# Rows of B kept in memory by adapter and row; two chunks of pair 0 copied out ahead of N4's low part

## What was changed

The scratch tensor is laid out by adapter, row and then part (high, low), instead of adapter, part, row; the store's destination becomes one dimension of 128 rows instead of 8 by 16. The host side repeats each column of A next to itself to match. The load of the scalings is issued ahead of three loads of x. ScalarE issues two of the four loads of B11, makes a copy of the identity, and issues the other two. In pair 1 VectorE copies chunks Z12 and Z21 of pair 0 right after N4 is formed and around the sum of Z11, and does the low part of Z11 before the low part of N4 (w_low(6)); ScalarE does x_high(6) after z_high of Z11.

```diff
--- before.py
+++ after.py
@@ -72,7 +72,7 @@
         scal = sb("scal", [P, 1], F32)
         cond_sb = sb("cond_sb", [1, B], I32)
         adapter_sb = sb("adapter_sb", [1, B], I32)
-        b_scratch = nc.dram_tensor("b_scratch", (NA, 2, R, 3 * HALF), F32).ap()
+        b_scratch = nc.dram_tensor("b_scratch", (NA, R, 2, 3 * HALF), F32).ap()
 
 
         b_raw = arena[:, 0:1024]
@@ -184,7 +184,7 @@
                                  ).then_inc(a_loaded, 16)
 
             def load_b(adapters, j):
-                rows = b_scratch[bass.ds(adapters[j], 1), :, :, j * HALF:j * HALF + O].rearrange("a v r o -> (a v r) o")
+                rows = b_scratch[bass.ds(adapters[j], 1), :, :, j * HALF:j * HALF + O].rearrange("a r v o -> (a r v) o")
                 for g in range(4):
                     sp.dma_start(b_sel[j][32 * g:32 * (g + 1), :].bitcast(F32), rows).then_inc(b_sel_loaded[j], 16)
 
@@ -210,10 +210,10 @@
             load_x0(0)
             sp.dma_start(adapter_sb[:, :], adapter).then_inc(idx_loaded, 16)
             sp.dma_start(cond_sb[:, :], cond).then_inc(idx_loaded, 16)
+            sp.dma_start(scal[:, :], scalings).then_inc(scal_loaded, 16)
             load_x0(1)
             load_x0(2)
             load_x0(3)
-            sp.dma_start(scal[:, :], scalings).then_inc(scal_loaded, 16)
             sp.dma_start(b_raw, b_t).then_inc(b_loaded, 16)
             load_w(B21[:, 0:1024], KH, 2, 0, b21_loaded[0])
             load_w(B21[:, 1024:2048], KH + 2, 2, 0, b21_loaded[1])
@@ -228,11 +228,10 @@
             sp.wait_ge(xa_done, 1)
             load_x(1, 0)
             for c in range(3):
-                hi, lo = b_parts(c)
-                sp.wait_ge(b_hi_ready, c + 1)
-                sp.dma_start(b_scratch[:, 0, :, c * HALF:(c + 1) * HALF], hi.bitcast(F32)).then_inc(b_saved, 16)
-                sp.wait_ge(b_lo_ready, c + 1)
-                sp.dma_start(b_scratch[:, 1, :, c * HALF:(c + 1) * HALF], lo.bitcast(F32)).then_inc(b_saved, 16)
+                for v, ready in enumerate((b_hi_ready, b_lo_ready)):
+                    sp.wait_ge(ready, c + 1)
+                    sp.dma_start(b_scratch[:, :, v, c * HALF:(c + 1) * HALF].rearrange("a r o -> (a r) o"),
+                                 b_parts(c)[v].bitcast(F32)).then_inc(b_saved, 16)
             sp.wait_ge(b_saved, 96)
             load_b(adapters, 0)
             load_b(adapters, 1)
@@ -543,9 +542,17 @@
                     act.wait_ge(final_done, 4 * p)
                 nc.scalar.copy(wc_hi[:, :, :], wc_raw[:, :, :]).then_inc(wc_hi_ready, 1)
 
-            for k in range(KH):
+            def load_b11(k):
                 act.dma_start(B11[:, HALF * k:HALF * (k + 1)], w_t[k * P:(k + 1) * P, 0:HALF]
                               ).then_inc(b11_loaded[k], 16)
+
+            load_b11(0)
+            load_b11(1)
+
+            act.wait_ge(ident_ready, 1)
+            nc.scalar.copy(m1[:, 0:P], ident[:, :])
+            load_b11(2)
+            load_b11(3)
 
 
             x0_high(0)
@@ -606,10 +613,10 @@
             x_high(5, 1, 0, 0, second=True)
             wc_high(1)
             take_u2(1, a_ps[1])
-            x_high(6, 1, 0, 0, second=True)
             act.wait_ge(t_ready, 5)
             w_high(6)
             z_high(1, Z11, a_ps[1])
+            x_high(6, 1, 0, 0, second=True)
             x_high(0, 2, 1, 0)
             x_high(1, 2, 1, 0)
             z_high(1, Z22, a_ps[1])
@@ -767,13 +774,13 @@
             x_low(4, 1, 0)
             dve.wait_ge(t_ready, 3)
             right_sum(N4, B21, T2)
+            out_copy(0, Z12, first=True)
             x_low(5, 1, 0)
             z_sum(1, Z11, a_ps[1])
+            out_copy(0, Z21, first=True)
+            z_low(1, Z11, a_ps[1])
             w_low(6, 13)
-            z_low(1, Z11, a_ps[1])
             x_low(6, 1, 0)
-            out_copy(0, Z12, first=True)
-            out_copy(0, Z21, first=True)
             z_sum(1, Z22, a_ps[1])
             x_low(0, 2, 1)
             z_low(1, Z22, a_ps[1])
@@ -910,7 +917,7 @@
         "adapter": np.asarray(itok_B_0_6).reshape(1, -1),
         "cond_w": np.asarray(L0_cond_weights),
         "w_t": np.asarray(L1_cond_W).T,
-        "a_t": np.concatenate([a_t, a_t], axis=3),
+        "a_t": np.repeat(a_t, 2, axis=3),
         "b_t": np.asarray(L1_cond_Bm).transpose(0, 2, 1).reshape(n_adapters * rank, -1),
         "scalings": np.repeat(np.asarray(L1_cond_scalings), rank).reshape(-1, 1),
     }
```

## The computation

```python
w = weights[conditions]                       # (128, 128, 128)
x = x + einsum('bct,bcd->bdt', x, w)          # conditional residual
H = einsum('btd,od->bto', x, W)
xa = einsum('btd,brd->btr', x, A[adapter_idx])
delta = einsum('btr,bor->bto', xa, Bm[adapter_idx]) * s_b
x = x + H + delta                             # x: (128, 128, 1024) f32
```

## The kernel as it stood

| what | value |
|---|---|
| median of 3 runs | 1562.36 us (1561.71 to 1563.91) |
| profiled execution, its own time | 1561.79 us |
| its span | 1559.9 us |
| TensorE busy | 1542.7 us (99%) |
| VectorE, ScalarE, GpSimd busy | 56%, 40%, 30% |
| mean granted clock of TensorE | 0.997 |
| TensorE waits for rows of B, pair 0 | 2.1 us (c_ps), then 1.6 us (d_ps) |
| TensorE waits put down to the copy of Z12 to the output buffer | 5.6 us, once |
| the four left sums of pair 2 on GpSimd, from 53.97 us | 2.87, 1.63, 3.31, 1.70 us |
| granted clock in 38 to 43 us and in 60 to 66 us | 0.72 and 0.60 |

### Its profile

How to read it: one execution, slowest core, us unless ns; L and a number is a source line. 1 busy time by engine, 2 the same in 40 slices (tenths; PEclk the granted TensorE clock), 3 DMA queues, 4 the chain that set the end, 5 groups by cost and what they waited for, 6 DMA issues and landing times.

```text
span 1559.9 us, 28922 instructions
## 1 busy us (share of the span) xinstructions
PE 1542.7 (99%) x8481; PEld 1256.9 (81%) x8481; DVE 872.9 (56%) x1170; ACT 629.2 (40%) x1230; POOL 475.6 (30%) x459
## 2 busy tenths in 40 slices
PE   8899999999999999999999999999999999999998
PEld 6688888888888888888888888888888888888887
DVE  7855655555556555555565565554655655555553
ACT  5434334343344344334343433434334434434432
POOL 5432332322323323223233233232332322322320
PEclk9899999999999999999999999999999999999999
DMA  7545445454454454444544544545445445444442
GB/s 256 165 143 180 126 148 155 137 162 135 140 179 124 148 170 130 154 142 142 170 131 141 179 127 148 160 132 161 134 142 178 124 148 169 132 153 146 138 143 81
DMA packets 119312, 232.99 MB, mean 149 GB/s; under 512 B 17794, under 2 KB 50564, under 8 KB 119300
## 3 DMA queue, kind: packets, MB, share of 16 engines
q1 hardware_dynamic: 118724, 231.81, 47.3%
q10 hardware_dynamic: 576, 1.05, 0.2%
HBM read 164.10 MB, written 68.68 MB: 149 GB/s over the span
## 4 chain that ended last, share of the span: by engine, by line
PE 96%; DMA 1%; DVE 1%; SPq 1%; issue 0%; ACT 0%; DVEq 0%; ACTq 0%
PE a_ps L302 44%; PE b_ps L302 23%; PE c_ps L302 11%; PE xa_ps L312 4%; PE out_ps L326 4%; PE out_ps L328 4%; PE out_ps L327 4%; PE a_ps L318 2%; PE b_ps L318 1%; PE c_ps L318 1%; DMA b_scratch<-x_lo 1%; DMA a_sel<-a_t_dram 0%; DVE arena L669 0%; DVE x_lo L686 0%; DVE z_parts L710 0%
## 5 line engine op out<-in xcount | busy, mean ns | idle before, releaser
L302 PE MATMUL a_ps<-w_parts,x_hi 128*128 128x512 f32 x2016 | 621.6, 390 | 0.0
L302 PEld LDWEIGHTS a_ps<-w_parts,x_hi 128*128 128x128 f32 x2016 | 379.2, 188 | 78.9
L302 PE MATMUL a_ps<-w_parts,x_lo 128*128 128x512 f32 x1008 | 392.5, 389 | 0.0
L302 PE MATMUL b_ps<-w_parts,x_hi 128*128 128x512 f32 x1008 | 319.0, 398 | 0.0
L686 DVE TENSOR_TENSOR x_lo<-x_sum,x_hi 128x512 fp32r<-128x512 f32 x252 | 221.6, 880 | 129.5 <-ACT x_hi L499 129.3
L302 PEld LDWEIGHTS b_ps<-w_parts,x_hi 128*128 128x128 f32 x1008 | 184.9, 188 | 47.7 <-issue 12.5
L302 PEld LDWEIGHTS a_ps<-w_parts,x_lo 128*128 128x128 f32 x1008 | 189.5, 188 | 39.4
L302 PE MATMUL b_ps<-w_parts,x_lo 128*128 128x512 f32 x504 | 196.3, 389 | 0.0
L513 ACT CAST z_parts<-m 128x512 fp32r<-128x512 f32 x128 | 79.6, 622 | 282.1 <-DVE m L703 282.1
L856 POOL TENSOR_TENSOR wc_lo<-wc_raw,wc_hi 128x256 fp32r<-128x256 f32 x64 | 48.6, 760 | 470.2 <-ACT wc_hi L544 470.2
L703 DVE TENSOR_TENSOR m<-c_ps,m 128x512 f32<-128x512 f32 x64 | 44.3, 692 | 214.5 <-PE c_ps L318 214.5
(11 more groups left out here) (82 smaller groups left out, 1945.8 us busy)
## 6 DMA issues: line engine op xcount, KB each, us to landing
b_sel<-b_scratch SPq DMA_DIRECT2D x512, 128.0 KB, 2.7
out_dram<-arena SPq DMA_DIRECT2D x256, 256.0 KB, 3.1
x_raw<-x_t_dram SPq DMA_DIRECT2D x32, 1024.0 KB, 5.5
arena<-x_t_dram SPq DMA_DIRECT2D x31, 1024.0 KB, 5.7
a_sel<-a_t_dram SPq DMA_DIRECT2D x128, 128.0 KB, 5.0
wc_raw<-cond_w_dram SPq DMA_DIRECT2D x128, 64.0 KB, 2.6
arena<-w_t_dram SPq DMA_DIRECT2D x2, 1024.0 KB, 9.8
arena<-w_t_dram ACTq DMA_DIRECT2D x4, 256.0 KB, 5.2
```

What stands on the lines that cost most here:

```text
L302: mm = nc.tensor.matmul(bank[:, :], lhs[s][:, t], w_parts[s][:, v, k, :], start=OPENS[s] and k == 0 and v == 0 and lhs is x_hi, stop=k == ...
```

## Forecast, written ahead of the run

TensorE was taken to bound the kernel in the steady pairs, leaving only idle time of the first 76 us to win. 3.7 + 0.5 = 4.2 us off 1562.36 gave about 1558.0, range 1555.8 to 1560.2.

## Measured

The kernel needs nearly the same time, 0.21% less.

| | before | after |
|---|---|---|
| median | 1562.51 us (22 runs, 1560.22 to 1564.14) | 1559.36 us (22 runs, 1558.55 to 1560.69) |
| ratio | | 0.9979, 95% interval 0.9973 to 0.9986 |
| profiled execution, its own time | 1561.79 us | 1558.71 us |
| its span | 1559.9 us | 1556.9 us |

The ratio is 3.3 us of 1562.51 (2.2 to 4.2 us by the interval). The predicted 1558.0 us lies 1.4 us under the median, the range of 1555.8 to 1560.2 holds it, and the interval lies on both sides of the bound of 0.2%, so it does not settle whether the gain is over that bound.

What follows compares the result with a forecast made beforehand.

Steps and rivals of the forecast that it cites:

- the stores end near 26 us and B comes about when TensorE asks for it: Start, stores of B: 2.3 MB at 384 GB/s takes 6.0 us, ending near 26 not 30.4; TensorE first asks at 32.7.
- only part of the saved time arrives: First final product: waits for VectorE's z_low of both chunks, ending at 40.06, so some 3.7 us earlier, not 5.
- The floor of 39.4: Pair 0: forecast start of the first final product, about 39.4 us against 43.25 before; the second at 40.1.
- the first final product needs the low parts of both results: Pair 0: the first final product was said to need VectorE's z_low of both chunks, done at 38.66 + 1.40 = 40.06.
- moving the copy frees almost nothing: Gap of 5.63 us at 64.74: GpSimd's wc_lo ends at 64.62, together with the Z12 copy; gap stays near 5 us.
- The half microsecond forecast for less contention on GpSimd: Left sums of pair 2: copies out of PSUM may contend less than VectorE's SBUF work, given 0.5 us.
- the new order of loads at the start is neutral: Start: the reordered weight loads change nothing, since the load of A ends that stretch.
- the two gates: VectorE's z_low holds the first final product; GpSimd's wc_lo, ending at 64.62, holds the second gap's product.
- the first term: First gap, stores of B: first final product at about 39.4 instead of 43.25, some 3.7 us earlier.
- the second: Second gap, before the product at 64.74: 0.5 us from less contention while the copies run inside the sums' stretch.

## Review

### Why the prediction was right, and where its sizes were off

The main cause: the six stores of B's rows used about half of the transfer engines, and the first read of B waits for all six. Their destination was 8 adapters by 16 rows, and the trace had 8 to 10 packets under way at any moment of 24 to 28 us; with one dimension of 128 rows it had 14 to 20. The engines' share at 24 to 26 us went from 0.53 to 1.01 and the rate from 205 to 388 GB/s, with packets of the same size. So the reads of B went out at 28.16 us instead of 30.57. With the store and its layout changed alone the kernel took 1559.79 us, 0.9981 of the kernel before, against 0.9979 for the whole change.

The Trainium skill, "DMA: Bandwidth & Descriptors", section "Why a DMA increments its semaphore by 16 and not by 1", says that a transfer uses the largest number of engines, up to 16, that divides the slowest dimension on both sides. By that rule it is 8 engines before and 16 after; the shares of 0.53 and 1.01 agree.

The gain can be followed to the first final product, that of pair 0's first result with the conditional weights, which began 2.87 us earlier (40.38 instead of 43.25). The second product with B's rows began 2.30 us earlier. The same work from there to the next low-rank input took 1.62 us less, since TensorE's clock had not fallen: in 38 to 41 us it was 0.54 before, so mostly at 1.2 instead of 2.4 GHz, and 1.00 after. The rest of the way, with a new wait of 0.98 us for VectorE, took 1.05 us of this back. In the four kernels with the new layout that work took 3.85 to 3.89 us, in the four with the old one 5.44 to 6.03, so the clock is more than half of these 2.87 us. The prediction named it and gave it no size.

The step that the stores end near 26 us and B comes about when TensorE asks for it was right in its effect and too early in its time. The full use of the engines ended near 26 us, but the last store landed near 28, with a share of 0.16 in the last two microseconds. TensorE's two waits of 2.1 and 1.6 us were gone in the changed kernel, in part because its TensorE came later. With the store alone 1.17 us of the second wait were left, and with the start put back in the changed kernel 1.61 us.

The step that only part of the saved time arrives was right in kind. In the changed kernel TensorE waited 0.98 us for VectorE's low part of the first result, which stands behind VectorE's work on weights and on x. Its size was off, and this is the main error of the sum: the first final product was forecast at 39.4 us, some 3.7 us earlier, and came 2.87 us earlier. With the store alone it came at 40.26, with the start put back at 39.96. The floor of 39.4 was read from one execution, in which VectorE reached these low parts at 38.66 and took 1.40 us for two; in the four kernels with the new layout it reached them at 39.09 to 39.53 and took 1.56 to 1.58 us. The prediction also says that the first final product needs the low parts of both results. It needs the first alone: it began at 40.38, while both were done at 41.09.

The step that moving the copy frees almost nothing was right, and it was the one on which the forecast turned: the trace of before put 5.63 us of waiting down to that copy. GpSimd's wc_low, the low part of the conditional weights that the same product needs, ended at 64.62 us when the product began at 64.74. With the copies moved alone (and what the change reorders around them) the kernel kept a wait of 5.12 us, now put down to wc_low, and took 0.9997 of the time. With wc_low moved alone, ahead of GpSimd's left sums of pair 2, it kept 5.62 us, put down to the copy, and took 1.0007. With both moved, in the changed kernel, the wait was 1.35 us and the time 0.9958, 0.0021 less than that of the whole change.

The half microsecond forecast for less contention on GpSimd was right as the effect of the copies' order, and almost nothing of it was left in the sum. From the first final product to that of pair 1 the order alone brought 21.49 us down to 21.00, and the order added to the changed store brought 21.90 down to 21.41. But the store alone had made the same stretch 0.41 us longer, 21.49 to 21.90, so the whole change gained 0.08 us there. Why the store lengthens it was not tried. All of this is read from single traces, and in the time it is below what can be measured.

The step that the new order of loads at the start is neutral, because the load of A ends that stretch, did not hold as told. The second block of x came about 1 us later in every kernel that has the new order. In the changed kernel TensorE waited 1.55 us for that block's low part where it had waited 0.44, its clock fell to 0.78 in 8 to 12 us, and it no longer waited for A (0.53 us before). That this cost little was not foreseen: the second product with B's rows began at 34.47 us in the changed kernel and at 34.93 with the start put back, since a TensorE that came earlier only waited longer for B. How much reaches the end is open: the start alone took 1.0003 (0.9994 to 1.0012), and undoing it in the changed kernel gave 0.9976 instead of 0.9979. Which of its two parts delays the block, the early load of the scalings or the split loads of B11, was not tried apart.

So the forecast gain of 4.2 us (which makes 1558.2 of 1562.36, told as 1558.0) was measured as 3.3 us (2.2 to 4.2). The cause and the two gates were as told. In the traces the first term was 2.87 us instead of 3.7, as a floor was read from a single early execution, and the second 0.08 instead of 0.5.

### What to carry to other kernels

When a trace names one releaser of a long wait, list every semaphore that the waiting instruction needs and look when each was last raised: two that end within 0.1 us of each other must both be moved; here neither alone gave a gain that could be measured. Here a store with an outer dimension of 8 entries showed itself as a share of the transfer engines of 0.53, with packets as fast as at full use; folding it into one dimension of 128 rows asked for another layout in memory and cost nothing that the runs show. A floor read from one trace should carry that trace's spread, and here a microsecond was a quarter of the gain.

### What the runs showed of the hardware that was not expected

GpSimd's additions of one size, 128x512, took from 1.28 to 3.31 us, depending on what VectorE did at the same time. In the kernel before, the third left sum of pair 2 took 3.31 us beside w_low(6), VectorE's low part of N4; after, 1.28 us, and then wc_low, half the size, took 2.77 us beside the same w_low(6), which itself took 3.35 us. With wc_low moved ahead of the left sums in the changed kernel, w_low(6) had no GpSimd sum beside it and took 2.28 us (the changed kernel, then that one):

```profile
56.05 1.28 POOL L849 TENSOR_TENSOR x_sum<-arena 128x512 f32<-128x512 f32 x1
...
57.81 3.35 DVE L670 TENSOR_TENSOR w_parts<-arena,w_parts 128x2048 fp32r<-128x2048 f32 x1
```

```profile
59.38 2.28 DVE L670 TENSOR_TENSOR w_parts<-arena,w_parts 128x2048 fp32r<-128x2048 f32 x1
```

The order of VectorE's work mainly chose which of GpSimd's instructions paid; from the first left sum to the end of wc_low it was 10.65 us before and 10.13 us after. The Trainium skill, "SBUF — State Buffer", section "SBUF: two separate sides", says that a VectorE instruction with two inputs in SBUF and a GpSimd instruction that reads SBUF exclude each other for a whole instruction: the first to start holds the ports that they share. These durations agree with that. VectorE's copies, which read PSUM, took 0.67 and 0.69 us each beside GpSimd's sums.
